# Running the merge stage inside the column scans of a two-layer selective-scan network

## What was changed

The separate merge stage is gone. A new guest class `Merge` runs inside the `col` stage: tile g of the merge is worked on at places 2g+16 and 2g+17, eight tiles behind the scans, so 18 places follow the last scan's own in the drain. It has one bank pair in PSUM (`bank`) and single buffers for `y_in`, `y_t`, `gate` and `gated`. The skip term is no longer added by VectorE: the four direction blocks of `W_merge` are summed and scaled by the skip vector once, and four more products per tile (`w_skip` times `xact`) go into the same accumulation. ScalarE, instead of VectorE, moves the transposed tiles out of PSUM. In the row stage's guest, the cut of x moves from pieces 0 to 2 to pieces 3 to 5 and the convolution of the first third from 4 to 6 to 7 to 9; Silu goes from piece 3 to 4, the transposes and their copy one piece later, the last step of softplus (Ln) from 3 to 2, and the copy of the record's middle part from 3 to 1, ahead of Silu.

```diff
-def pipeline(eng, body, per_trip, trips, depth):
+def pipeline(eng, body, per_trip, trips, depth, peeled=PEELED):
 
     total = per_trip * trips
-    for trip in range(PEELED):
+    for trip in range(peeled):
         for place in range(per_trip):
             body(Stage(trip, place, per_trip, total))
-    with eng.Fori(PEELED, trips) as trip:
+    with eng.Fori(peeled, trips) as trip:
         for place in range(per_trip):
             body(Stage(trip, place, per_trip, total))
     for n in range(depth):
@@ -544,12 +544,12 @@
...
@@ -544,12 +544,12 @@
             self.select(pe, 2).then_inc(self.sel_ready, 1)
         if cur and cur[1] % 2 == 0:
             g = 2 * cur[2] + cur[1] // 2
-            if n == 4:
+            if n == 7:
                 pe.wait_ge(self.x_cut, g + 1)
                 if since(g, 1):
                     pe.wait_ge(self.sel_copied, g)
-            if n in (4, 5, 6):
-                self.convolve(pe, 0, range(3 * (n - 4), 3 * (n - 3)))
+            if n in (7, 8, 9):
+                self.convolve(pe, 0, range(3 * (n - 7), 3 * (n - 6)))
             if n == 12:
                 self.convolve(pe, 1, range(TAPS))
         if cur and cur[1] % 2 == 1:
@@ -558,7 +558,7 @@
                 mm = self.convolve(pe, 2, range(3 * n, 3 * n + 3))
                 if n == 2:
                     mm.then_inc(self.conv_ready, 1)
-            if n == 6:
+            if n == 7:
                 pe.wait_ge(self.silu_done, g + 1)
                 for sub in range(SUBS):
                     for h in range(2):
@@ -575,25 +575,26 @@
     def scalar(self, act, s, n):
         wide = self.bank[:].rearrange("p b (a c) -> p (b a) c", a=2)[:, 0:SUBS, :]
         cur, old = s.at(0), s.at(2)
-        if cur and cur[1] % 2 == 0 and n < 3:
+        if cur and cur[1] % 2 == 0 and n in (3, 4, 5):
             g = 2 * cur[2] + cur[1] // 2
-            if n == 0:
+            dx = n - 3
+            if dx == 0:
                 act.wait_ge(self.x_loaded, 16 * (g + 1))
                 if since(g, 1):
                     act.wait_ge(self.conv_ready, g)
-            a = act.activation(self.x_var[0:CM, n, :].rearrange("c (r w) -> c r w", w=WW),
-                               self.xp[:].rearrange("c (r w) -> c r w", w=PADDED)[:, :, n:n + WW], ACT.Copy)
-            if n == 2:
+            a = act.activation(self.x_var[0:CM, dx, :].rearrange("c (r w) -> c r w", w=WW),
+                               self.xp[:].rearrange("c (r w) -> c r w", w=PADDED)[:, :, dx:dx + WW], ACT.Copy)
+            if dx == 2:
                 a.then_inc(self.x_cut, 1)
         if cur and cur[1] % 2 == 1:
             g = 2 * cur[2] + cur[1] // 2
-            if n == 3:
+            if n == 4:
                 act.wait_ge(self.conv_ready, g + 1)
                 if since(g, 1):
                     act.wait_ge(self.u_done, g)
                 act.activation(self.x_tm[:], wide[:, :, 0:DI], ACT.Silu).then_inc(self.silu_done, 1)
                 act.preload_act_table_set("natural_log_exp_and_others")
-            if n == 7:
+            if n == 8:
                 act.wait_ge(self.tr_ready, g + 1)
                 if since(g, 1):
                     act.wait_ge(self.x_stored, 16 * g)
@@ -621,7 +622,7 @@
                 act.activation(self.mag[:], self.vals[:, :, 0:DI], ACT.Abs).then_inc(self.sp_step, 1)
                 act.wait_ge(self.sp_step, 4 * g + 2)
                 act.activation(self.mag[:], self.mag[:], ACT.Exp, scale=-1.0).then_inc(self.sp_step, 1)
-            if n == 3:
+            if n == 2:
                 act.wait_ge(self.sp_step, 4 * g + 3)
                 act.activation(self.mag[:], self.mag[:], ACT.Ln, bias=1.0).then_inc(self.sp_step, 1)
             if n == 11:
@@ -631,7 +632,7 @@
                 act.activation(self.rec[:, :, 0:REC], self.vals[:], ACT.Copy).then_inc(self.hi_done, 1)
         if old and old[1] % 2 == 1:
             g = 2 * old[2] + old[1] // 2
-            if n == 3:
+            if n == 1:
                 act.wait_ge(self.rest_done, g + 1)
                 act.activation(self.rec[:, :, REC:2 * REC], self.rest[:], ACT.Copy).then_inc(self.mid_done, 1)
             if n == 11:
@@ -673,7 +674,200 @@
             dve.tensor_tensor(self.rec[:, :, 2 * REC:3 * REC], self.rest[:], self.rec[:, :, REC:2 * REC], ALU.subtract).then_inc(self.lo_done, 1)
 
...
+class Merge:
+    DIRS = 4
+    BLOCKS = DIRS * DI // 128
+    PAIRS = BLOCKS // 2
+    SHARES = BLOCKS + 2
+    WEIGHTS = 7
+    LOAD_AT = 8
+    STORE_AT = 10
+    BEGIN = 16
+    LAGS = BEGIN + 2
...
+    def sync_load(self, sp, g, k, b, par, y_stored, per_tile):
+        if k == 0:
+            for stored in y_stored:
+                sp.wait_ge(stored, per_tile * 3 * (b + 1))
+        if since(g, 1):
+            sp.wait_ge(self.tr_ready, g * 2 + g)
+            sp.wait_ge(self.gate_done, g)
+        sp.dma_start(self.xs[:], self.x_dram[b, :, (k * SEQ + 1) * PADDED:((k + 1) * SEQ + 1) * PADDED]).then_inc(self.x_loaded, 16)
+        if since(g, 2):
+            sp.wait_ge(self.merged, g - 1)
+        sp.dma_start(self.xact[:, par], self.scratch["xact"][b, k].rearrange("h p t -> p h t")).then_inc(self.xact_loaded[par], 16)
+        sp.dma_start(self.y_in[:], self.scratch["y"].rearrange("(b k s p) e -> b k p s e", b=IMAGES, k=CHUNKS, s=SUBS)[b, k]).then_inc(self.y_loaded, 16)
+
+    def sync_store(self, sp, g, k, b):
+        sp.wait_ge(self.out_done, g + 1)
+        sp.dma_start(self.x_next[b, :, (k * SEQ + 1) * PADDED:((k + 1) * SEQ + 1) * PADDED], self.out_sb[:]).then_inc(self.stored, 16)
+
...
+    def share(self, pe, par, n):
+        m, j = divmod(n, self.SHARES)
+        to = self.bank[0:HD, m, 0:CH]
+        if j < self.BLOCKS:
+            mm = pe.matmul(to, self.w_merge[:, j, m * HD:(m + 1) * HD], self.y_t[:, j // self.PAIRS, j % self.PAIRS, :], start=(j == 0), stop=False)
+        else:
+            h = j - self.BLOCKS
+            mm = pe.matmul(to, self.w_skip[:, h, m * HD:(m + 1) * HD], self.xact[:, par, h, :], start=False, stop=(h == 1))
+        return mm
+
+    def gate_half(self, pe, h):
+        pe.matmul(self.bank[0:HD, h, 0:CH].rearrange("p (r c) -> p r c", r=SEQ), self.w_gate[:, h * HD:(h + 1) * HD],
+                  self.xs[:].rearrange("p (r w) -> p r w", w=PADDED)[:, :, 1:1 + WW], start=True, stop=True).then_inc(self.gate_ready, 1)
+
+    def tensor(self, pe, s, n):
+        cur, old = s.at(self.BEGIN), s.at(self.BEGIN + 2)
+        if old and old[1] % 2 == 0 and n == 2:
+            g = 2 * old[2] + old[1] // 2
+            pe.wait_ge(self.gated_done, g + 1)
+            for h in range(2):
+                mm = pe.matmul(self.bank[0:CM, 0, 0:CH], self.w_out[:, h, :], self.gated[:, h, :], start=(h == 0), stop=(h == 1))
+            mm.then_inc(self.out_ready, 1)
+        if not cur:
+            return
+        par = cur[1] // 2
+        g = 2 * cur[2] + par
+        if cur[1] % 2 == 0:
+            if n == 2:
+                pe.wait_ge(self.x_loaded, 16 * (g + 1))
+                if since(g, 1):
+                    pe.wait_ge(self.gated_done, g)
+                self.gate_half(pe, 1)
+            if n == 4:
+                if since(g, 1):
+                    pe.wait_ge(self.out_done, g)
+                self.gate_half(pe, 0)
+            if n in (7, 9, 11):
+                pair = (n - 7) // 2
+                if pair == 0:
+                    pe.wait_ge(self.gate_done, g + 1)
+                    pe.wait_ge(self.y_loaded, 16 * (g + 1))
+                else:
+                    pe.wait_ge(self.tr_copied, self.PAIRS * g + pair)
+                for half in range(2):
+                    at = (pair + self.PAIRS * half) * 128
+                    for sub in range(SUBS):
+                        mm = pe.transpose(self.bank[:, half, sub * 128:(sub + 1) * 128], self.y_in[:, sub, at:at + 128], self.ident[:])
+                mm.then_inc(self.tr_ready, 1)
+            if n == 12:
+                pe.wait_ge(self.tr_copied, self.PAIRS * (g + 1))
+                pe.wait_ge(self.xact_loaded[par], 16 * (cur[2] + 1))
+                for share in range(4):
+                    self.share(pe, par, share)
+        elif n < 12:
+            mm = self.share(pe, par, 4 + n)
+            if n == 11:
+                mm.then_inc(self.merged, 1)
+
+    def scalar(self, act, s, n):
+        cur, old = s.at(self.BEGIN), s.at(self.BEGIN + 2)
+        if old and old[1] % 2 == 0 and n == 3:
+            g = 2 * old[2] + old[1] // 2
+            act.wait_ge(self.out_ready, g + 1)
+            if since(g, 1):
+                act.wait_ge(self.stored, 16 * g)
+            act.activation(self.out_sb[:].rearrange("p (r w) -> p r w", w=PADDED)[:, :, 1:1 + WW],
+                           self.bank[0:CM, 0, 0:CH].rearrange("p (r w) -> p r w", w=WW), ACT.Copy).then_inc(self.out_done, 1)
+        if cur and cur[1] % 2 == 0:
+            g = 2 * cur[2] + cur[1] // 2
+            if n == 5:
+                act.wait_ge(self.gate_ready, 2 * g + 2)
```

(135 more changed lines are left out.)

162 lines of the change are left out of this document (removed).

## The program it belongs to

```python
x_ssm, x_gate = jnp.split(x_flat @ W_in, 2, axis=-1)       # 192 channels each
x_2d = silu(depthwise_conv3x3(x_ssm) + conv_b)
B, C, delta = x @ W_sB, x @ W_sC, softplus(x @ W_sd + b_sd)
# h = exp(delta*A)*h + delta*B*x ; y = C.h + x*D, 16 states per channel, 48 steps
y1, y2 = scan(rows, forward), scan(rows, backward)
y3, y4 = scan(columns, forward), scan(columns, backward)
y_merged = concatenate([y1, y2, y3, y4], axis=-1) @ W_merge + b_merge
out = (y_merged * silu(x_gate)) @ W_out
```

## Where the time went without the edit

| what | value |
|---|---|
| time, median of 3 | 7748.26 us (7741.96 to 7749.24) |
| the profiled execution's own time | 7730.89 us |
| its span | 7729.1 us |
| busy in the span: PE / DVE / ACT / POOL | 73% / 79% / 59% / 25% |
| column scans, start of the first and of the last forward scan | 2485.9 and 4382.4 us |
| merge stage, first weight load issued and last move out of PSUM | 4412.5 and 5020.7 us |

### Profiler output for the unedited kernel

The page is one execution under the profiler, slowest core; times in us unless marked ns, Lnnn a source line. Parts: engine busy times, 40 slices in busy tenths (PEclk is TensorE's granted clock), DMA queues, the critical chain, the costliest instruction groups (busy, mean ns, idle before and its releaser), DMA issues. The chain is left out here.

```text
span 7729.1 us, 178243 instructions
## 1 busy us (share of the span) xinstructions
PE 5650.6 (73%) x69896; PEld 3756.5 (49%) x69896; DVE 6138.8 (79%) x2272; ACT 4557.8 (59%) x6152; POOL 1907.2 (25%) x1025
## 2 busy tenths in 40 slices
PE   6888888888884666666666599989965555555587
PEld 5665656666653444444444455588852222222243
DVE  4888888898887999999999833323339999999755
ACT  5666766666674555555555311157756666666565
POOL 0000000000003788888888500001110000000001
PEclk8889888988886878777787799999976777676788
DMA  3434444344333333333333355434433333333354
GB/s 66 74 69 75 76 76 75 75 74 75 75 74 48 53 51 53 53 54 52 54 52 52 78 168 167 138 85 109 107 92 55 55 55 54 56 55 56 68 121 102
DMA packets 1156800, 584.36 MB, mean 76 GB/s; under 512 B 932336, under 2 KB 1109824, under 8 KB 1146880
## 3 DMA queue, kind: packets, MB, share of 16 engines
q1 hardware_dynamic: 1156096, 574.29, 37.5%
HBM read 363.16 MB, written 211.17 MB: 74 GB/s over the span
## 5 line engine op out<-in xcount | busy, mean ns | idle before, releaser
L835 POOL TENSOR_TENSOR c_diag<-col_c_raw,col_mask 128x96 f32<-128x96 f32 x192 | 1556.0, 8133 | 411.4 <-PE col_p_y L884 332.5
L947 ACT ACTIVATE col_decay<-col_p_fill,col_neg_a 128x768 f32<-128x768 f32 x576 | 555.9, 1031 | 846.4 <-DVE col_drive L995 792.5
L989 DVE TENSOR_TENSOR_SCAN col_ahead<-col_decay,col_drive 128x4704 f32<-128x4704 f32 x96 | 965.0, 10052 | 33.2 <-ACT col_drive L950 33.2
L1351 DVE TENSOR_TENSOR_SCAN seq_inputs<-seq_decay,seq_inputs 128x1568 f32<-128x1568 f32 x288 | 983.6, 3416 | 3.2
L989 DVE TENSOR_TENSOR_SCAN row_ahead<-row_decay,row_drive 128x4704 f32<-128x4704 f32 x96 | 955.2, 9950 | 6.6 <-PE row_p_y L884 6.1
L995 DVE TENSOR_TENSOR_SCAN col_drive<-col_decay,col_drive 128x4704 f32<-128x4704 f32 x96 | 955.9, 9957 | 3.3
L995 DVE TENSOR_TENSOR_SCAN row_drive<-row_decay,row_drive 128x4704 f32<-128x4704 f32 x96 | 955.4, 9952 | 0.2
L947 ACT ACTIVATE row_decay<-row_p_fill,row_neg_a 128x768 f32<-128x768 f32 x576 | 571.3, 1015 | 416.2 <-PE row_p_fill L864 375.7
L884 PE MATMUL col_p_y<-col_drive,c_diag 128*32 128x96 f32 x9216 | 458.5, 354 | 398.1 <-DVE col_drive L995 397.2
L1290 ACT ACTIVATE seq_inputs<-seq_p_fill 128x768 f32<-128x768 f32 x576 | 527.8, 916 | 307.8 <-DVE seq_inputs L1351 155.1
L835 POOL TENSOR_TENSOR c_diag<-row_c_raw,row_mask 128x96 f32<-128x96 f32 x192 | 122.9, 673 | 2258.1 <-PE row_p_y L884 2175.7
(11 more groups left out here) (162 smaller groups left out, 9719.6 us busy)
## 6 DMA issues: line engine op xcount, KB each, us to landing
u_rows<-rec_dram SPq DMA_DIRECT2D x1152, 72.0 KB
merge_y_in<-y_dram SPq DMA_DIRECT2D x48, 1152.0 KB, 5.7
rec_dram<-row_p_rec SPq DMA_DIRECT2D x48, 972.0 KB, 5.5
dt_rows<-rec_dram SPq DMA_DIRECT2D x576, 72.0 KB
u_rows<-u_seq_dram SPq DMA_DIRECT2D x576, 72.0 KB
y_dram<-row_y_sb SPq DMA_DIRECT2D x288, 96.0 KB, 2.2
y_dram<-col_y_sb SPq DMA_DIRECT2D x288, 96.0 KB, 2.2
b_diag<-rec_dram SPq DMA_DIRECT2D x1536, 4.5 KB
```

Source lines behind the costliest of these rows:

```text
L835: c = pool.tensor_tensor(c_diag[k][:, j::4, j * SEQ:(j + 1) * SEQ], c_raw[k][:, j::4].unsqueeze(2).broadcast_to([128, STEPS // 4, SEQ]), m ...
L947: act.activation(place_of(decay[h], group), pieces(p_fill[n % RING]), ACT.Exp, scale=neg_a[:, 0:1]).then_inc(decay_out, 1)
L989: dve.tensor_tensor_scan(flat(ahead[:]), flat(decay[h][:]), flat(drive[h][:]), 0.0, ALU.mult, ALU.add).then_inc(scanned[0], 1)
L1351: v = dve.tensor_tensor_scan(tile, flat(decay[h][:, third * HD // 3:(third + 1) * HD // 3, :]), tile, 0.0, ALU.mult, ALU.add)
```

## On the chip

The kernel now needs 1.4% more time.

The changed kernel takes 7851.72 us (median of 3, 7821.61 to 7874.84) against 7748.26 us before; the ratio is 1.0136, 95% interval [1.0118, 1.0155]. It is about 104 us slower, where 433 us less had been forecast. The profiled execution took 7851.72 us, with a span of 7849.9 us. The profiled execution of the kernel before was 17 us faster than that kernel's median, so the two spans differ by more than the two medians.

What follows compares the result with a forecast made beforehand. The prediction took VectorE's scans to bound the row and column stages, and PE the merge stage. Its terms gave 7748 - 175 - 620 + 150 + 200 = 7303 us, rounded up to 7315 us, range 7190 to 7450 us.

Steps and rivals of the forecast that it cites:

- Dropping the merge stage: After the last column scan: the separate merge stage, bound by PE, goes; about 620 us gained.
- The drain: After the scans: the last eight tiles merge alone, steps in series, about 25 us each; 200 us lost.
- The work that the guest adds to TensorE: Column stage: merge work of 12.1 us per tile grows by four products to near 15 us, on top of 26 us.
- The step that failed: Column scans with merging: PE about as full as VectorE, with in-order waits; 3.8 us per tile, 150 us lost.
- The way to be wrong that the forecast named: Merging tiles: PE and ACT hold each other up, some 17 us per tile; row stage gains nothing; about 8008 us.
- VectorE's part: Column stage: VectorE takes two gating operations of 0.6 us, so 1.2 us per merging tile.
- The row stage: Row stage: earlier copies remove VectorE's waits; 3.7 of 5.1 us for each of 48 tiles, 175 us gained.

## Review

### Why the forecast of a gain was wrong

The forecast was 7315 us from four terms: 175 us gained in the row stage, 620 us gained by dropping the separate merge stage, 150 us lost in the column scans, 200 us lost in a drain of eight tiles. The kernel took 7852 us against 7748 us. Of the 537 us between forecast and result, about 380 us lie in the column scans and about 200 us in the row stage and its ends (175 us not gained, 23 us lost); a drain 17 us shorter than forecast and smaller differences are taken off these.

**The main cause.** In the changed kernel the column scans, first to last, took 2427.3 us instead of 1896.5 us, 530.8 us more. With 182.5 us of drain that is 713 us, for a merge stage that had cost 619 us. A place lasted 20.0 us before, bound by VectorE. With a merge guest it lasts as long as TensorE's step: 24.6 us in odd places, 25.0 us in even ones, and 30.7 to 36.8 us in one of four, where TensorE's loop turns.

**Dropping the merge stage: right.** 619 us were there to be had, as taken.

**The drain: right.** 182.5 us for eight tiles against 200 us; a tile took 21.7 to 25.7 us against 25 us.

**The work that the guest adds to TensorE: a little low.** The forecast added 15 us to 26 us, 41 us per tile. TensorE's measured work per tile is 24.60 + 19.13 = 43.7 us. One product cost 0.82 to 0.85 us between fills, not the 0.65 us that it takes back to back; leaving four of them out made the odd places 3.4 us shorter. About 1.0 us of the 43.7 us is an effect of the waits: with two of them gone, the same work in even places took 18.1 us instead of 19.1 us, at a higher granted clock.

**The step that failed: work was taken for pace.** In the changed kernel TensorE's work fills the period, and every wait in its order adds to the time. The forecast made TensorE "about as full as VectorE" and allowed 3.8 us per tile over VectorE's 40 us for everything, waits with ScalarE included. TensorE's work alone, 43.7 us, used that up. Two kinds of waiting came on top:

- In even places TensorE waits 5.87 us for ScalarE: for the gate behind a table load of 1.28 us (1.31 us), for the drive pieces that stand behind Silu and the second table load (1.35 and 0.43 us), and twice for the copy of transposed channels out of the one PSUM bank pair (1.41 and 1.36 us). With Copy in place of Silu and without table loads the even places fell from 25.0 to 21.5 us, and the odd ones did not move: 127 us less in the scans. The two waits for copies out of PSUM were still there; no run took them away.
- At each turn of TensorE's loop its own instructions are late. 18 turns cost 5.7 to 11.8 us each, 144 us together (the sum of the long places over 25.0 us). With TensorE's loop written out, all other engines looping as before, these went: 144.5 us less in the scans, and a kernel of 7714 us, ratio 0.9965 [0.9953, 0.9976] to the kernel before, where the changed kernel has 1.0136 [1.0118, 1.0155]. Before the change the turns were there too, 57.7 us in 20 turns, inside TensorE's idle time: the column places next to them lasted 20.0 us like the others.

Per tile the two make 5.87 + 144/40 = 9.5 us, for 40 tiles 380 us. The forecast fell short by 531 - 150 = 381 us there. Work, exchange with ScalarE and turns of the loop thus account for the column stage. Each was tested alone, the first two in part; nothing was tried with all of them removed at once.

**The way to be wrong that the forecast named.** It priced TensorE and ScalarE holding each other up at 17 us per tile, together with a row stage that gains nothing, at 8008 us, and gave a slower kernel a chance of 0.04. This is the outcome in kind. A tile became 13.3 us longer (531 us over 40), of which 5.9 us were waits for ScalarE, 3.6 us turns of the loop, which the forecast did not have, and the rest TensorE's work beyond the 40 us that VectorE had set.

**VectorE's part.** The gating operations were priced rightly (0.61 us each), but they are not on the path that sets the time: in odd places VectorE waits 3.27 us for TensorE behind them.

**The row stage: wrong.** The forecast read VectorE's wait for the copy of the record's middle part (183.1 us) as a gain of 175 us once the copy came earlier, and took VectorE's scans as what bounds the stage. But a row place with the guest in it lasted 23.3 to 26.0 us for 19.9 us of scans. With the new order alone the kernel took 7757 us against 7742 us (ratio 1.0016 [1.0007, 1.0026]). The wait moved: VectorE now waits 212.5 us for TensorE's forward reduction. The kernel before already showed this limit, one instruction on. These two lines are of its timelines, TensorE's reduction and VectorE's next scan:

```profile
1232.41 4.35 PE L884 MATMUL row_p_y<-row_ahead,c_diag 128*32 128x96 f32 x96
...
1236.84 9.96 DVE L989 TENSOR_TENSOR_SCAN row_ahead<-row_decay,row_drive 128x4704 f32<-128x4704 f32 x1
```

The reduction ends at 1236.76 us and the scan that may overwrite its input starts at 1236.84 us. Not every place is as tight: in the 89 row places that have one, the reduction ended 0.07 to 0.95 us ahead of the scan, 0.57 us in the mean. So with TensorE's reductions where they were, taking away a wait of 4.1 us per tile could bring each of its two places forward by less than 1 us. For more the reduction had to come earlier as well, and TensorE itself waited 376 us for ScalarE's decay and drive pieces between 100 and 2300 us. That TensorE is part of the row chain under both orders shows where six of the 27 taps of a tile's convolution were left out: 51 us less with the new order, 36 us less with the old, and 7701 and 7705 us cannot be told apart. But six taps are 2.1 us of TensorE's work per tile, 96 us for 45 tiles, so TensorE's work alone does not set the pace; ScalarE's chain, for which TensorE waits, is the likely rest, which was not tested. Of the 15 us that the new order costs, 9.4 us lie ahead of the first row scan (at 119.1 us instead of 109.7 us); why the places did not get shorter stays open. One sign is the clock: the first third's convolution, now among the fills of pieces for which TensorE has waited, runs at a granted clock of 0.50 in part of the tiles. Three taps then take 2.29 us instead of 1.24 us; over 1.6 us took 8 of 133 such groups before, and 32 of 135 after. First the kernel before, then the one after (timeline of TensorE):

```profile
1227.75 1.24 PE L529 MATMUL row_p_bank<-row_p_w_conv,row_p_x_var 96*128 96x192 f32 x6
```

```profile
1243.03 2.29 PE L529 MATMUL row_p_bank<-row_p_w_conv,row_p_x_var 96*128 96x192 f32 x6
```

### What to carry to other kernels

Before work is moved into another stage as a guest, add up for each engine its work per period and then its waits in its own order: an engine with 43.7 us of work in a period of 40 us takes 53 us if 9.5 us of waits and loop turns stand in its order. Idle time that hides such waits is not free room. Where a wait is to be removed, look at what else the waiting engine needs and when that came: a second condition that is met less than 1 us earlier caps the gain there, unless it comes earlier too.

### What the runs showed of the hardware

A turn of a loop costs TensorE time for its instructions. It showed as 7.42 and 2.31 us before its first instructions behind one turn, 6.6 us in the mean of 14 turns ((50.8 + 41.8) / 14), and 2.9 us per turn in the shorter loop body before the change (57.7 us in 20 turns of its column stage). With TensorE's loop written out it was zero, and the instruction queue moved 39 packets less (496 instead of 535). The Trainium skill, Runtime: NRT & Kernel Launch, section "Instruction fetch mechanics", says that instructions are prefetched in sequence and that a taken branch to a page outside the current window waits for a DMA fetch of it; the traces agree in that the holes stand only at turns and went with them. A turn cost more than its idle time: the places there were 8.0 us longer in the mean. The same work took 20.9 us in them instead of 19.1 us, and the granted clock was 0.50 in the hole from 3439 to 3444 us. The turns were unequal (5.7 to 11.8 us), and no run shows why.

TensorE's granted clock fell after short waits. In the even place it was 1.00 from 3494.80 to 3508 us, and these windows of the kernel after show it behind two waits of 1.3 to 1.4 us:

```profile
3510.00:3515.00 5.00, 3.54 (x28) 2.90 (x28) 4.76 (x1) 3.27 (x5) 0.00 (x0) 0.50 0.40 40
3515.00:3519.80 4.80, 4.80 (x99) 4.19 (x98) 0.02 (x1) 0.81 (x1) 0.00 (x0) 0.57 0.57 147
```

0.50 is the lower of its two levels, 1.2 GHz of 2.4 GHz. Six transposes took 1.54 us there and 0.87 us at 1.00. The forward reduction of 96 instructions took 4.38 us at 0.57 and 4.35 us at 1.00, so it lost nothing. The Trainium skill, TensorE: Matmul & The Clock Gate, "Part 1: The HAM clock gate", describes a gate that halves TensorE's clock when it has been less busy; the trace agrees.

GpSimd's products that started while VectorE ran a scan ended only when the scan had ended. Before the change 238 of the 578 tiles of `c_diag` started inside a scan, and every one ended 0.16 to 0.17 us after that scan; after the change it was 164 of 578, and every one did so again. All others took 0.37 us at the median, also those beside a gating operation of VectorE. Here is one tile that took 7.13 us and the three behind it that took 1.02 us together, from the column stage of the kernel after, with the scan that ended at 3490.14 us (timelines of VectorE and GpSimd):

```profile
3480.18 9.96 DVE L1205 TENSOR_TENSOR_SCAN col_drive<-col_decay,col_drive 128x4704 f32<-128x4704 f32 x1
3483.17 7.13 POOL L1038 TENSOR_TENSOR c_diag<-col_c_raw,col_mask 128x96 f32<-128x96 f32 x1 [51.99 <-PE col_p_y L1087]
3490.27 1.02 POOL L1038 TENSOR_TENSOR c_diag<-col_c_raw,col_mask 128x96 f32<-128x96 f32 x3
```

So the means of a `c_diag` tile (8.1 us in the column stage before and 2.9 us after, 0.67 us in the row stage before and 2.56 us after) tell how many started inside a scan and how long it still ran, not how long the work is. No engine is seen to wait for them in either trace between 100 and 5100 us, so they are off the critical path here.
